# Eight of sixteen softmax dots moved from GpSimd to VectorE products, with a block maximum by VectorE transposes and unnormalised weights

## The diff under test

- GpSimd's two products per tile go. VectorE makes them, part 2 behind the first norm's statistics and part 3 behind the centring of that norm. ScalarE sums them as before, now with the bias inside the instruction.
- The block maximum of the logits no longer goes over TensorE twice: VectorE reduces, transposes 32x32, reduces and transposes back. It stands behind all 16 dots, and the second norm's mean stands behind its first half.
- The weights are the exponentials themselves; the inverse of their sum is applied to the mean and the mean square. The sum over a block moves on TensorE from before the query to before the weighted sums, and its reciprocal on VectorE from before the query bias to behind the key bias, ahead of the block maxima of the data.
- ScalarE squares the data first in the period, and the exponential of the logits moves behind the evacuation of the attention's input.

```diff
-        product = sb("product", P, JR, D)
-        products_of = {part: sb(f"products{part}", P, JR, D) for part in (2, 3)}
+        product = [sb(f"product{i}", P, JR, D) for i in range(2)]
...
-        logit_max, block_max, block_max4 = sb("logit_max", P, ST), sb("block_max", ST, BL), sb("block_max4", ST, BL, Q)
-        shifted, expo, weight = sb("shifted", P, ST * JR), sb("expo", P, ST * JR), sb("weight", P, ST * JR)
-        expo_sum, inv_sum = sb("expo_sum", P, ST), sb("inv_sum", P, ST)
+        row_max, row_max_t = sb("row_max", P, SQ), sb("row_max_t", P, SQ)
+        block_max, block_max_t = sb("block_max", P, SQ // Q), sb("block_max_t", P, SQ)
+        shifted, expo = sb("shifted", P, ST * JR), sb("expo", P, ST * JR)
+        expo_sum, inv_sum = sb("expo_sum", P, ST), sb("inv_sum", P, 1)
...
-            def products(tile, part):
-
-                t, p, n = tile
-                product = products_of[part]
-                pool.wait_ge(x_in[p], 64 * (n + 1))
-                done(pool, f"dot{part}", tile, 1)
-                pool.tensor_tensor(product[:], xx[p][:, 0, part * JR * D:(part + 1) * JR * D].rearrange("p (j d) -> p j d", j=JR),
-                                   wproj[:].rearrange("p (a d) -> p a d", a=1).broadcast_to([P, JR, D]), ALU.mult).then_inc(S[f"prod{part}"], 1)
-                done(pool, f"prod{part}", tile)
-                pool.tensor_tensor(product[:, :, 0], product[:, :, 0], wproj_b[:].broadcast_to([P, JR]), ALU.add).then_inc(S[f"prod{part}b"], 1)
-
...
-                done(pool, "weighted", tile)
+                done(pool, "exped", tile)
                 done(pool, "summed", tile, 1)
                 pool.tensor_tensor(spread[:].rearrange("p s j b -> p (s j) b"),
-                                   weight[:].rearrange("p (c a) -> p c a", a=1).broadcast_to([P, ST * JR, BL]),
+                                   expo[:].rearrange("p (c a) -> p c a", a=1).broadcast_to([P, ST * JR, BL]),
                                    block_mask.rearrange("p (a b) -> p a b", a=1).broadcast_to([P, ST * JR, BL]),
                                    ALU.mult).then_inc(S["spreaded"], 1)
...
             def period(A, B, C):
-                if A:
-                    products(A, 2)
-                    products(A, 3)
                 if C:
                     residual_bias(C)
                     add_aug(C)
...
             def sum_products(tile, part):
 
-                product = products_of[part]
-                done(act, f"prod{part}b", tile)
+                done(act, f"prod{part}", tile)
                 done(act, "shifted", tile, 1)
                 for j in range(JR):
                     c = part * JR + j
-                    last = act.activation(product[:, j, :], product[:, j, :], ACT.Copy, accum_out=logit[:, c:c + 1])
+                    last = act.activation(product[part % 2][:, j, :], product[part % 2][:, j, :], ACT.Identity, bias=wproj_b_part[:, 0:1],
+                                          accum_out=logit[:, c:c + 1])
                 last.then_inc(S[f"dot{part}"], 1)
...
             def exp_logits(tile):
                 done(act, "shifted", tile)
+                done(act, "esummed", tile, 1)
+                done(act, "spreaded", tile, 1)
                 act.activation(expo[:], shifted[:], ACT.Exp).then_inc(S["exped"], 1)
 
             def mean_and_square(tile):
                 done(act, "summed", tile)
-                act.activation(mean_var[:, 0, :], bank[0][:, 0:D], ACT.Copy).then_inc(S["meaned"], 1)
-                act.activation(mean_sq[:], bank[0][:, 0:D], ACT.Square).then_inc(S["msqed"], 1)
+                done(act, "rdenned", tile)
+                act.activation(mean_var[:, 0, :], bank[0][:, 0:D], ACT.Copy, scale=inv_sum[:, 0:1]).then_inc(S["meaned"], 1)
+                act.activation(mean_sq[:], bank[0][:, 0:D], ACT.Square, scale=inv_sum[:, 0:1]).then_inc(S["msqed"], 1)
...
             def period(A, B, C):
                 if A:
+                    squares(A)
+                if B:
+                    if not A:
+                        exp_gates(0, 0, EARLY)
+                if A:
                     sum_products(A, 2)
                     sum_products(A, 3)
-                    exp_logits(A)
-                if B:
-                    if not A:
-                        exp_gates(0, 0, EARLY)
+                if B:
                     attention_in(B)
                     evacuate_a(B)
                 if A:
-                    squares(A)
+                    exp_logits(A)
                     if not B:
                         setup()
...
-            def logit_max_rows(tile):
-                done(pe, "lmaxed", tile)
-                pe.transpose(bank[1][0:ST, 0:P], logit_max[:], ident).then_inc(S["lmaxT"], 1)
-
-            def block_max_cols(tile):
-
-                done(pe, "bmaxed", tile)
-                pe.matmul(bank[1][:, P:P + ST], block_max4[:].rearrange("s b q -> s (b q)"),
-                          ident[0:ST, 0:ST], start=True, stop=True).then_inc(S["bmaxT"], 1)
-
             def block_sums(tile):
+
                 done(pe, "esummed", tile)
-                pe.matmul(bank[1][:, P:P + ST], same_block, expo_sum[:], start=True, stop=True).then_inc(S["denned"], 1)
+                done(pe, "rdenned", tile, 1)
+                for s in range(ST):
+                    last = pe.matmul(bank[1][s * BL:(s + 1) * BL, 0:1], block_mask, expo_sum[:, s:s + 1],
+                                     start=True, stop=True, tile_position=(0, s * BL))
+                last.then_inc(S["denned"], 1)
...
             def period(A, B, C):
                 if B:
                     project_stats(B)
-                    hold_clock(2)
-                if A:
-                    logit_max_rows(A)
-                    hold_clock(2)
-                    block_max_cols(A)
+                if A:
+                    hold_clock(4)
                 if C:
                     project_out(C)
                     if not A and not B:
@@ -818,8 +802,6 @@
                         table(0)
                 if B:
                     transpose_a(B)
-                if A:
-                    block_sums(A)
                 if B:
                     query(B)
                     key(B)
@@ -827,6 +809,7 @@
                 if C:
                     transpose_z(C)
                 if A:
+                    block_sums(A)
                     weighted_sums(A)
...
-                done(dve, f"dot{1 - part}", tile, 1 - part)
+                done(dve, f"dot{part + 2}", tile, 1)
+                if part == 0:
+                    done(dve, "shifted", tile, 1)
                 for c in range(part * JR, (part + 1) * JR):
-                    last = dve.tensor_tensor_reduce(out=product[:, c % JR, :], in0=xx[p][:, 0, c * D:(c + 1) * D], in1=wproj[:],
+                    last = dve.tensor_tensor_reduce(out=product[part % 2][:, c % JR, :], in0=xx[p][:, 0, c * D:(c + 1) * D], in1=wproj[:],
                                                     scale=1.0, scalar=wproj_b[:, 0:1], op0=ALU.mult, op1=ALU.add,
                                                     accum_out=logit[:, c:c + 1])
                 last.then_inc(S[f"dot{part}"], 1)
+
+            def products(tile, part):
+
+                t, p, n = tile
+                done(dve, f"dot{part - 2}", tile)
+                dve.tensor_tensor(product[part % 2][:], xx[p][:, 0, part * JR * D:(part + 1) * JR * D].rearrange("p (j d) -> p j d", j=JR),
+                                  wproj[:].rearrange("p (a d) -> p a d", a=1).broadcast_to([P, JR, D]), ALU.mult).then_inc(S[f"prod{part}"], 1)
...
-            def logit_max_of_rows(tile):
-                for part in range(1, ST):
+            def logit_max(tile):
+
+                for part in range(ST):
                     done(dve, f"dot{part}", tile)
-                dve.tensor_reduce(logit_max[:], logit[:].rearrange("p (s j) -> p s j", j=JR), AX.X, ALU.max).then_inc(S["lmaxed"], 1)
-
-            def logit_max_of_blocks(tile):
-                done(dve, "lmaxT", tile)
-                dve.tensor_reduce(block_max[:], bank[1][0:ST, 0:P].rearrange("s (b q) -> s b q", q=Q), AX.X, ALU.max).then_inc(S["bmaxed0"], 1)
-                done(dve, "bmaxed0", tile)
-                dve.tensor_copy(block_max4[:], block_max[:].rearrange("s (b a) -> s b a", a=1).broadcast_to([ST, BL, Q])).then_inc(S["bmaxed"], 1)
-
-            def per_block(ap):
-
-                return ap.rearrange("p (s a) -> p s a", a=1).broadcast_to([P, ST, JR])
+                done(dve, "rmaxT", tile, 1)
+                dve.tensor_reduce(row_max[:, 0:ST], logit[:].rearrange("p (s j) -> p s j", j=JR), AX.X, ALU.max).then_inc(S["rmaxed"], 1)
+                done(dve, "rmaxed", tile)
+                done(dve, "bmaxed", tile, 1)
+                dve.transpose(row_max_t[:], row_max[:]).then_inc(S["rmaxT"], 1)
+
+            def block_max_rows(tile):
+                done(dve, "rmaxT", tile)
+                done(dve, "bmaxT", tile, 1)
```

(75 more changed lines are left out.)

## What the kernel has to compute

```python
blocks = x.reshape(B, n_blocks, bs, D)                       # bs = 16, D = 256
w = jnp.einsum('bnkd,do->bnko', blocks, w_proj_w)[..., 0] + w_proj_b[0]
w = jax.nn.softmax(w, axis=-1)
wmean = jnp.einsum('bnk,bnkd->bnd', w, blocks)
diff = blocks - wmean[:, :, None, :]
wvar = jnp.einsum('bnk,bnkd->bnd', w, diff * diff)
wstd = jnp.sqrt(wvar + VAR_EPS)
bmax = blocks.max(axis=2)
stats = jnp.concatenate([wmean, wstd, bmax], axis=-1)
out = jnp.einsum('bnf,fd->bnd', stats, s_proj_w) + s_proj_b  # then layer norm, plus pos_emb
```

## Where the time went without the edit

| | |
|---|---|
| device time, median of 3 runs | 785.38 us (784.91 to 790.16) |
| span of the profiled execution | 791.6 us |
| one full period (the same reciprocal, L973, at 399.83 and 428.05 us) | 28.2 us |
| TensorE matmul busy | 663.0 us (84%) |
| VectorE busy | 565.4 us (71%) |
| GpSimd busy | 493.8 us (62%) |
| ScalarE busy | 414.2 us (52%) |
| GpSimd products of parts 2 and 3 (L381) | 113.6 us, 48 of 2366 ns |
| fused VectorE dots (L925) | 129.8 us, 192 of 730 ns |

### One profiled run, no edit

The page is one execution under the profiler, slowest core; times in us unless marked ns, Lnnn a source line. Parts: engine busy times, 40 slices in busy tenths (PEclk is TensorE's granted clock), DMA queues, the critical chain, the costliest instruction groups (busy, mean ns, idle before and its releaser), DMA issues. The chain is left out here.

```text
span 791.6 us, 11310 instructions
## 1 busy us (share of the span) xinstructions
PE 663.0 (84%) x3060; PEld 390.1 (49%) x3060; DVE 565.4 (71%) x1364; ACT 414.2 (52%) x1021; POOL 493.8 (62%) x615
## 2 busy tenths in 40 slices
PE   0687897897897898898889889889789889797688
PEld 0245455555455555554545544655554555453344
DVE  4447777878858868858877777877687886778453
ACT  2544645746636656556565565574574664542222
POOL 2737856856856875765785675685585687464122
PEclk9987999999989999989999899999899999899679
DMA  8613333303303311311320320330330330100000
GB/s 331 261 48 113 108 120 119 114 13 115 118 6 114 118 62 58 119 54 65 119 102 17 119 103 16 119 113 10 116 113 10 116 115 4 60 7 0 15 3 0
DMA packets 22959, 65.98 MB, mean 83 GB/s; under 512 B 3472, under 2 KB 9952, under 8 KB 22432
## 3 DMA queue, kind: packets, MB, share of 16 engines
q1 hardware_dynamic: 22944, 65.80, 24.1%
HBM read 62.57 MB, written 3.09 MB: 83 GB/s over the span
## 5 line engine op out<-in xcount | busy, mean ns | idle before, releaser
L925 DVE CUSTOM_DVE_ANT_0 product<-xx,wproj,wproj_b 128x256 f32<-128x256 f32 x192 | 129.8, 730 | 11.4 <-DMA xx<-in_x 10.6
L732 PE MATMUL psum<-mats,aT 128*128 128x512 f32 x288 | 131.9, 607 | 2.8 <-ACT aT L555 0.8
L720 PE MATMUL psum<-mats,stats 128*128 128x256 f32 x288 | 87.8, 468 | 46.7 <-DVE stats L944 43.7
L381 POOL TENSOR_TENSOR products<-xx,wproj 128x1024 f32<-128x1024 f32 x48 | 113.6, 2366 | 11.6 <-DMA xx<-in_x 11.5
L720 PEld LDWEIGHTS psum<-mats,stats 128*128 128x128 f32 x288 | 65.1, 233 | 67.1 <-ACT stats L540 29.0
L696 PE MATMUL psum<-xx,spread 128*32 128x512 f32 x768 | 90.2, 611 | 3.6 <-POOL spread L396 3.6
L367 POOL TENSOR_TENSOR ve<-mv,const 128x1 f32<-128x1 f32 x96 | 18.2, 190 | 119.0 <-DVE mv L990 119.0
L511 ACT ACTIVATE xx<-xx 128x4096 f32<-128x4096 f32 x24 | 86.6, 3609 | 0.1
L732 PEld LDWEIGHTS psum<-mats,aT 128*128 128x128 f32 x288 | 53.3, 192 | 63.3 <-issue 58.0
L411 POOL TENSOR_TENSOR kb<-qb,kb 128x512 f32<-128x512 f32 x24 | 74.9, 3122 | 12.0 <-issue 6.1
L520 ACT ACTIVATE products<-products 128x256 f32<-128x256 f32 x192 | 76.6, 400 | 0.0
(11 more groups left out here) (164 smaller groups left out, 1348.2 us busy)
## 6 DMA issues: line engine op xcount, KB each, us to landing
xx<-in_x SPq DMA_DIRECT2D x92, 512.0 KB, 5.6
mats<-in_mats SPq DMA_DIRECT2D x1, 3596.0 KB, 19.1
pos<-in_L_tok_pos_emb SPq DMA_DIRECT2D x48, 64.0 KB, 2.6
tower_out<-h SPq DMA_DIRECT2D x47, 64.0 KB, 2.0
experts<-in_experts SPq DMA_DIRECT2D x1, 2048.0 KB, 8.0
rows<-in_rows SPq DMA_DIRECT2D x1, 1796.0 KB, 11.3
xx<-in_zeros SPq DMA_DIRECT2D x2, 512.0 KB, 4.1
xx<-in_experts SPq DMA_DIRECT2D x1, 1024.0 KB, 4.7
```

Source lines behind the costliest of these rows:

```text
L381: pool.tensor_tensor(product[:], xx[p][:, 0, part * JR * D:(part + 1) * JR * D].rearrange("p (j d) -> p j d", j=JR), wproj[:].rearrange("p ...
L720: last = pe.matmul(bank[4][:, 0:D], stats[p][:, c, :], sproj[:, c, :], start=(c == 0), stop=False)
L732: last = pe.matmul(to, aT[:, c, :], w[:, c, :], start=(c == 0), stop=(c == 1))
L925: last = dve.tensor_tensor_reduce(out=product[:, c % JR, :], in0=xx[p][:, 0, c * D:(c + 1) * D], in1=wproj[:], scale=1.0, scalar=wproj_b[: ...
```

## Expected

No engine bounds the kernel; a chain through tile B does, 28.2 us per full period. Terms 3.1 + 1.5 + 1.5 - 1.0 - 1.0 = +4.1 us, times 22 to 24 periods, about +95 us: 880 us, range 825 to 930.

## On the chip

Slower: a run takes 13.5% more time than it did.

| | before | after |
|---|---|---|
| device time, median | 785.29 us | 892.7 us (892.4 to 894.86) |
| ratio | | 1.1346, 95% interval 1.1289 to 1.1402 |
| span of the profiled execution | 791.6 us | 890.3 us |
| VectorE busy | 565.4 us | 606.0 us |
| GpSimd busy | 493.8 us | 367.5 us |

What follows compares the result with a forecast made beforehand.

Steps and rivals of the forecast that it cites:

- The second norm's mean behind products, sums and half the logit maximum: VectorE, from first norm's statistics to second norm's mean: about 6.0 us instead of 2.8, +3.1 us on the chain.
- Query and key at the low clock: TensorE, idle over 3 us before the attention's transposes, may then lose 1.5 us more on query and key.
- The reciprocal in front of the data's block maxima: VectorE: block maxima start at least 1.8 us later, scores behind them have 1.17 us of slack; +1.5 us.
- The decay multiply: VectorE: falls from 1.42 us beside GpSimd's product to about 0.45; -1.0 us.
- The stats projection: TensorE: a shorter gap before the projection may give back 1.0 us of its low clock.
- way to a faster kernel: Projection wholly at full clock (-2.5 us) and quick decay (-1.0) outweigh delays (+2.9): 770 us; chance of faster 0.08.
- the dots: Fused dots ahead of the first norm's statistics: get cheaper, but already end when the projection does; no term in the sum.

## Looking back

### Why the prediction was right, and which of its terms were not

**Direction and size.** It forecast 880 us in 825 to 930, from a period 4.1 us longer; measured were 892.7 us and 4.63 us. The main cause is what the pooling (tile A) puts in front of the attention's chain: VectorE, in whose order the chain's next steps stand behind them, waits for ScalarE's sums and exponential, and TensorE, kept waiting 5.57 us for the attention's input, then does query and key at the low clock. Three changes undo it one after the other. With the second norm's mean moved ahead of the logit maximum the kernel took 845.5 us. With the sum of the exponentials moved behind the query bias as well it took 827.2 us. With TensorE also kept busy in the wait that is left, by seven unused multiplications, it took 784.1 us, the time of the kernel before (786.95 us beside it, ratio 0.9953, interval 0.992 to 0.9987).

The added work, two VectorE products of 1.22 us per tile, is still in that last kernel, and it is not free: from the first norm's statistics to the second norm's mean it takes 4.52 us against 2.95 before. The quicker decay multiply and fused dots make up for it (0.95 and 0.65 us in their stretches). Nor is it the old period that came back. In the kernel before, every fourth period is 31.4 us long and the others 28.2; in the last kernel all are about 28.7, half a us longer than the short ones. No run put the unused multiplications into the kernel before, so how much of the 43 us they would have given there, and what the added work costs by itself, stays open.

**The second norm's mean behind products, sums and half the logit maximum: +3.1 us forecast, +3.46 measured** (2.95 to 6.41 us from the first norm's statistics). Right in mechanism, and slightly small, mostly because one ScalarE sum cost 494 ns where 400 ns was taken from before. Moving the mean alone returned 47 of the 107 us.

**Query and key at the low clock: +1.5 us forecast; the stretch grew by 2.13** (5.73 to 7.86 us from the mean to the query bias). The clock fell as forecast, to 0.57 over query and key after TensorE had worked 0.67 of 6.2 us. What the prediction missed is a second wait in the same stretch: the exponential now comes behind the evacuation of the attention's input, and VectorE waited 3.82 us for it ahead of the query bias. Of these, 1.28 us were the table load of ScalarE's exponential, which had lain in idle time before; and behind the wait tile C's residual sum took 1.20 us instead of 0.49 beside a GpSimd product. Keeping TensorE's clock up alone gave 2.5 us; keeping it up after the second norm's mean and that wait were moved away gave 43 us. A term of the sum was thus right in size as half of a pair, and wrong as a price of its own.

**The reciprocal in front of the data's block maxima: +1.5 us forecast, +0.75 measured** (5.82 to 6.57 us from query bias to scores). This is a step that failed. It counted the delay of the maxima and left out what GpSimd does meanwhile: with the key and query product no longer beside the maxima, that product fell from 3.21 to 1.26 us. And taking the delay back did not pay: with the maxima alone ahead of the reciprocal again the kernel took 908.2 us, because in 11 of 24 tiles they then stretched GpSimd's offset for the third tile from 0.19 to about 1.8 us, and z and the weighted sums came later for it. With the second norm's mean and the exponential at their old places too, the same order of the maxima cost nothing (6.13 us from query bias to scores). Its price hangs on what GpSimd does beside it.

**The decay multiply: -1.0 us forecast, -0.95 measured** (4.14 to 3.19 us from new state to the end of the block maxima; the instruction went from 1.42 to 0.43 us once no GpSimd product ran beside it).

**The stats projection: -1.0 us forecast, -0.68 measured** (5.65 to 4.97 us). The size is near by luck; this step failed too. The forecast expected the gain from the projection's clock, and its way to a faster kernel (-2.5 us) rested on the same. The projection did run wholly at full clock, and was over at 473.05 us in the period looked at. But the statistics of the first norm started only at 474.20, right behind the last fused dot: VectorE's order holds them. It was so before: in the periods with the projection at full clock, which are half of them, this stretch took 5.54 to 5.67 us, no less than with it at the low clock (5.54 to 5.65). The wait ahead of the projection was 1.9 to 2.1 us there, not the 2.4 us that the forecast went by. What gave the 0.68 us are the dots, from 730 to 647 ns in the mean, eight in a row; two of them still took 1.50 and 0.94 us beside GpSimd's additions, which only moved. The forecast had said that the dots end when the projection does, and so counted them as no limit.

So the sum came out near, in part because its errors had both signs: the norm's delay was too small by 0.4 us, query and key by 0.6, the projection's gain too large by 0.3, and the reciprocal's price too large by 0.75.

### What to carry to other kernels

Price an instruction that moves onto an in-order engine by what then stands behind it, not by its length: here one 0.17 us instruction behind a wait for another engine cost 47 us. When two waits end side by side, taking away either can show almost nothing (2.5 us here, against 43 us once the other was gone), so test them together before calling one harmless. A place that was good for one order of readiness (the exponential ahead of the attention's input) can be the wrong one after a change has made its operands late. Before a term counts on an engine's full clock, look for a period that already has it, and see whether the chain was any shorter there.

### What the runs showed of the hardware that was not expected

VectorE operations with two inputs in SBUF and GpSimd operations stretch each other far beyond their own size: 0.19 to 1.86 us for a one-column GpSimd product beside the block maxima, 0.48 to 1.50 us for a fused dot, 0.49 to 1.20 us for a residual sum. Less GpSimd work did not end that; it changed which pairs met.

In the kernel before, the low clock falls in different places. In two periods of four, each of about 28.2 us, it met the stats projection (0.68), where the fused dots ended with it. In one of 31.5 us the projection ran at 1.00 and the low clock met the output projection, for which VectorE then waited 4.26 us. In the fourth, of 28.2 us again, both ran at full clock. So the low clock on the stats projection cost that kernel nothing, and on the output projection about 3 us in that one period. The timeline and a window of the long one:

```profile
452.21 3.78 PE L765 MATMUL psum<-mats,oT 128*128 128x256 f32 x8
```

```profile
452.20:456.00 3.80, 3.80 (x10) 2.60 (x9) 0.26 (x2) 0.82 (x2) 1.07 (x4) 0.50 0.00 0
```

Those eight instructions took 1.99 us in the period before it. With the waits moved and TensorE kept busy, the periods lie at 28.6 to 28.8 us, longer than the short ones of before and without the long ones.
